# Moving the low parts of the odd hidden units from GpSimd to VectorE in a fused attention and expert kernel

**Trace summary.** How to read it: one execution, slowest core, us unless ns; L and a number is a source line. 1 busy time by engine, 2 the same in 40 slices (tenths; PEclk the granted TensorE clock), 3 DMA queues, 4 the chain that set the end, 5 groups by cost and what they waited for, 6 DMA issues and landing times.

```text
span 1321.4 us, 24162 instructions
## 1 busy us (share of the span) xinstructions
PE 1293.8 (98%) x8491; PEld 1196.3 (91%) x8491; DVE 1162.8 (88%) x2594; ACT 700.0 (53%) x1424; POOL 234.7 (18%) x179
## 2 busy tenths in 40 slices
PE   5799999999999999999999999999999999999998
PEld 4699999999999999999999999999999999999998
DVE  6898998989989898898989989899898988989865
ACT  4454564545546455554655645455554645546443
POOL 5221212111121121111112111121201211121011
PEclk9899999999999999999999999999999999999999
DMA  3555646556464566646556465564646566466444
GB/s 125 158 182 160 196 140 194 177 178 199 148 195 151 193 182 195 184 148 193 175 188 205 132 201 169 185 192 156 202 145 198 174 203 191 147 183 180 141 150 150
DMA packets 192089, 230.09 MB, mean 174 GB/s; under 512 B 40672, under 2 KB 141024, under 8 KB 191968
## 3 DMA queue, kind: packets, MB, share of 16 engines
q1 hardware_dynamic: 154160, 180.30, 44.6%
q10 hardware_dynamic: 37808, 48.24, 10.9%
HBM read 157.17 MB, written 71.30 MB: 173 GB/s over the span
## 4 chain that ended last, share of the span: by engine, by line
PE 92%; DVE 4%; DMA 2%; SPq 1%; issue 1%; ACT 0%; POOL 0%; DVEq 0%
PE ps L992 9%; PE ps L994 9%; PE ps L993 9%; PE ps_acc L1139 9%; PE ps_acc L1141 9%; PE ps_acc L1137 9%; PE ps L1116 8%; PE ps L1117 7%; PE ps L1118 7%; PE ps_acc L1073 5%; PE ps_acc L1075 5%; PE ps_acc L1074 5%; SPq L463 1%; DMA prob<-square_scratch 1%; DMA gates<-gate_scratch 1%
## 5 line engine op out<-in xcount | busy, mean ns | idle before, releaser
L578 POOL TENSOR_TENSOR h_lo<-hid,h_hi 128x512 fp32r<-128x512 f32 x128 | 179.0, 1399 | 954.4 <-ACT h_hi L592 954.4
L1141 PE MATMUL ps_acc<-dn_hi,h_lo 128*128 128x256 f32 x1024 | 289.6, 283 | 0.0
L1139 PE MATMUL ps_acc<-dn_lo,h_hi 128*128 128x256 f32 x1024 | 289.4, 283 | 0.0
L1137 PE MATMUL ps_acc<-dn_hi,h_hi 128*128 128x256 f32 x1024 | 289.1, 282 | 0.2 <-DVE h_lo L874 0.2
L592 ACT ACTIVATE h_hi<-hid 128x512 fp32r<-128x512 f32 x256 | 160.8, 628 | 143.9 <-DVE hid L868 82.3
L1137 PEld LDWEIGHTS ps_acc<-dn_hi,h_hi 128*128 128x128 f32 x1024 | 195.3, 191 | 8.0 <-DVE h_lo L874 0.8
L1139 PEld LDWEIGHTS ps_acc<-dn_lo,h_hi 128*128 128x128 f32 x1024 | 195.5, 191 | 6.2
L1141 PEld LDWEIGHTS ps_acc<-dn_hi,h_lo 128*128 128x128 f32 x1024 | 195.5, 191 | 0.0
L1073 PE MATMUL ps_acc<-v_hi,pt_hi 128*128 128x256 f32 x576 | 162.6, 282 | 0.3 <-DVE pt_lo L848 0.2
L1075 PE MATMUL ps_acc<-v_hi,pt_lo 128*128 128x256 f32 x576 | 162.6, 282 | 0.0
L1074 PE MATMUL ps_acc<-v_lo,pt_hi 128*128 128x256 f32 x576 | 162.6, 282 | 0.0
(11 more groups left out here) (125 smaller groups left out, 3123.7 us busy)
## 6 DMA issues: line engine op xcount, KB each, us to landing
gates<-gate_scratch SPq DMA_DIRECT2D x512, 128.0 KB, 3.4
out<-xres ACTq DMA_DIRECT2D x64, 256.0 KB, 4.6
xp<-in_xs ACTq DMA_DIRECT2D x15, 1024.0 KB, 6.1
square_scratch<-xp SPq DMA_DIRECT2D x30, 512.0 KB, 3.0
xp<-square_scratch SPq DMA_DIRECT2D x30, 512.0 KB, 5.1
xres<-in_x ACTq DMA_DIRECT2D x60, 256.0 KB, 4.2
square_scratch<-prob SPq DMA_DIRECT2D x16, 512.0 KB, 3.7
prob<-square_scratch SPq DMA_DIRECT2D x16, 512.0 KB, 6.1
```

What stands on the lines that cost most here:

```text
L578: nc.gpsimd.tensor_tensor(h_lo[:, 1], hid[:, 1], h_hi[:, 1].bitcast(F32), ALU.subtract).then_inc(h_low_odd, 1)
L1137: nc.tensor.matmul(to, hi, dn_hi[:, hc], start=opens and t == 0, stop=False, skip_group_check=True)
L1139: nc.tensor.matmul(to, hi, dn_lo[:, hc], start=False, stop=False, skip_group_check=True)
L1141: ins = nc.tensor.matmul(to, lo, dn_hi[:, hc], start=False, stop=closes, skip_group_check=True)
```

**Timings so far.**

| | before |
|---|---|
| time, median of 3 runs | 1324.02 us (1323.14 to 1324.96) |
| profiled execution: time, span | 1323.43 us, 1321.4 us |
| TensorE busy | 1293.8 us, 98% |
| VectorE busy | 1162.8 us, 88%, 2594 instructions |
| ScalarE busy | 700.0 us, 53% |
| GpSimd busy | 234.7 us, 18%, 179 instructions |
| odd low parts on GpSimd (line 578) | 128 of 1399 ns, 179.0 us |
| granted TensorE clock | 0.996 |

**Task.**

```python
xn = _layernorm(x)
# attention: q, k, v = xn @ Wq, xn @ Wk, xn @ Wv
scores = where(causal, q @ k.T / sqrt(256), -inf)
attn = softmax(scores) @ v
# experts: 16 of size 64, the best 4 by sigmoid(xn @ expert_sel.T), weights normalised
hidden = relu(einsum('btd,edh->bteh', xn, keys))
ffn = (einsum('bteh,ehv->btev', hidden, values)[chosen 4] * weight).sum(2)
out = x + attn + ffn
```

**Patch.** GpSimd's function for odd units goes. VectorE forms the low parts of all units, the odd ones at their place in the list of work, and signals the same semaphores as before.

```diff
-            def odd_unit_low(r, u):
-
-                pool.wait_ge(h_high, NU * r + u + 1)
-                nc.gpsimd.tensor_tensor(h_lo[:, 1], hid[:, 1], h_hi[:, 1].bitcast(F32),
-                                        ALU.subtract).then_inc(h_low_odd, 1)
-
             for step in WORK:
                 kind = step[0]
-                if kind == "L" and step[2] % 2:
-                    odd_unit_low(*step[1:])
-                elif kind == "M" and step[3] in (4, 8):
+                if kind == "M" and step[3] in (4, 8):
                     inverse_deviation(step[1], step[3] // 4 - 1)
@@
             def unit_low(r, u):
                 dve.wait_ge(h_high, NU * r + u + 1)
                 nc.vector.tensor_tensor(h_lo[:, u % 2], hid[:, u % 2], h_hi[:, u % 2].bitcast(F32),
-                                        ALU.subtract).then_inc(h_low, 1)
+                                        ALU.subtract).then_inc(h_low_odd if u % 2 else h_low, 1)
@@
-                elif kind == "L" and step[2] % 2 == 0:
+                elif kind == "L":
                     unit_low(*step[1:])
```

**Outcome.** Slower: a run takes 3.0% more time than it did.

The changed kernel takes 1363.78 us (1363.38 to 1366.75) against 1324.02 us: ratio 1.0305, 95% interval 1.0291 to 1.0319, so 39.8 us slower. The profiled execution took 1366.75 us, with a span of 1364.6 us and a granted clock of 0.992. It is the slowest of the four executions, and its span is 43.2 us longer than that of the profile before: 3.7 us of that lie ahead of the second row's first unit product, where TensorE's granted clock from 50 to 90 us was 0.91 against 1.00 before; 38.7 us lie in the 14 middle rows and 0.8 us in the last.

A forecast was written before the change was run, and what follows sets the result against it. The prediction took TensorE, busy 79.95 of 80 us, to bound the steady part; late low parts would cost 2.5 us per row, 35 us over 14 rows, taking 1322 us to 1357 us, range 1342 to 1368.

The forecast's parts named there:

- TensorE bounds the kernel; VectorE's total load fits: Steady part: TensorE busy 79.95 of 80 us; VectorE, at 72.41 before, still fits with the added subtractions.
- The product of unit 13 loses 0.9 us, and that of unit 15 starts 2.3 us late with that included: End of a row: unit 13's low part follows the expert choice, unit 15's both query low parts; TensorE waits about 2.3 us.
- 0.2 us at the product of unit 5, and all other spots have slack or a shorter gating ahead: Other odd low parts in VectorE's order: 0.2 us per row lost at unit 5, most others placed without loss.
- The first and the last row have more room: First and last row of the batch: other orders with more room, so only 14 rows count.
- 2.5 us per row, 14 rows, 35 us: Loss at the products of units 13, 15 and 5: 2.5 us per row, 35 us over 14 rows.
- 29 us come back from gating, and a few more: VectorE's gating from SBUF without GpSimd subtractions beside it: 128 x 0.22 = 29 us go, a few more elsewhere.
- The busy time of 75 to 76 us in 80: VectorE's busy time in the steady part after the change: about 75 to 76 of 80 us, which still fits.

**Why the prediction held, and where its steps missed.**

The prediction was 1357 us, 1342 to 1368; measured 1363.78 us. Unit 13 and unit 15 are two of the eight odd units of a row of the batch; a unit's product is TensorE's multiplication that reads its low part, gating is VectorE's instruction that applies the experts' weights to a unit, and a middle row is any but the first and the last.

**Main cause.** TensorE had no slack (79.95 of 80 us busy), and VectorE executes its instructions in the order of the program. Two of the eight odd low parts of a middle row came to stand behind other work of VectorE, so that their products began late: that of unit 13 behind the last step of the expert choice, that of unit 15 behind two low parts of the queries. With these two alone on VectorE the kernel took 1355.34 us against 1323.77 us; with all others there and these two back on GpSimd, 1330.56 us; with all on VectorE and only these two earlier in its order, 1332.00 us. So most of the loss lies in where two subtractions stand, not in that VectorE forms them. The Trainium skill's "PSUM — Partial Sum Buffer" (Engine vs sequencer instructions) calls VectorE's queue strictly first in, first out; the traces agree, as moving two list entries per row moved the starts of these subtractions and took 1363.78 us to 1332.00 us.

**TensorE bounds the kernel; VectorE's total load fits.** Right. VectorE kept up with the middle rows once three entries had been moved: 79.98 us per row against 79.97 by the median, with 511.78 us busy in 560 us, and 1326.62 us in all.

**The product of unit 13 loses 0.9 us, and that of unit 15 starts 2.3 us late with that included.** Right in kind and nearly in size: by the starts of the matmuls 0.66 + 0.11 = 0.77 us at unit 13 and 1.47 + 0.10 = 1.57 us more at unit 15, together 2.34 us.

**0.2 us at the product of unit 5, and all other spots have slack or a shorter gating ahead.** Wrong. In a middle row the product of unit 5 starts on time, with only its second matmul 0.04 us late. The step that failed was to take the spot of unit 3's low part for one with slack: VectorE stood 1.13 us there until ScalarE had rounded the unit, and through the low part of the probabilities, the exponential and the copy of a sum this reached a product of another chain, 0.4 us later. The forecast followed only the products that read a low part, and not what stands behind a waiting one. With this low part moved behind the transposition of the normed input as well, the kernel took 1326.62 us instead of 1332.00 us, and the row lost its 0.4 us. That the forecast's 0.2 us covered half of these 0.4 us was luck.

**The first and the last row have more room.** Only in part. The product of unit 5, on time in the middle rows, waits there in the changed kernel: 1.05 us in the first row and 0.46 us in the last, against 0.11 us in both before.

**2.5 us per row, 14 rows, 35 us.** A row took 82.77 us against 79.97, so 2.8 us and 39 us in all. On 1324 us the forecast's own 35 us make 1359 us; it started from 1322 us, as if something came back, and nothing did.

**29 us come back from gating, and a few more.** The mechanism was right and the size too small. Gating from SBUF gave back 116.6 - 86.4 = 30.2 us, as said, but 87.5 us of new low parts raised VectorE's busy time by only 21.8 us, so 65.7 us came back. Beside the gating these are, by groups, 13.2 us of one difference of the normed input (1569 to 744 ns, 16 times), 6.4 us of the norm (453 to 404 ns by the mean, 128 times), 3.4 us of the low parts of probabilities with 896 columns and 3.8 us of the difference in the expert choice; the other 8.7 us are spread over small groups and were not followed. TensorE gained nothing from it: even with all three waits removed the kernel took 1326.62 us. The busy time of 75 to 76 us in 80 that the forecast gave VectorE was 73.1 us (511.78 / 7) once TensorE no longer waited.

**What to carry to other kernels.**

Before an operation is moved to another engine, look up in the timeline when its consumer starts on the bottleneck engine, and place it in the new engine's order so that it ends before that; the sum of busy times (here 5.4 us per row against 7.6 us of idle time) tells nothing of it. In an engine that works in order, look also at what stands behind an operation that must wait: here a wait of 1.1 us for a rounded operand, which the product that reads the result did not feel, held up a different chain. Of the 8 places in a middle row 5 cost nothing to speak of here (0.04 us at one), and even with the other three moved the change bought no time (1326.62 us against 1323.77), since VectorE's time was not what TensorE waited for.

**What the runs showed of the hardware.**

A GpSimd subtraction holds up VectorE instructions beside it that read two operands from SBUF. In the timeline of the kernel before:

```profile
724.23 1.30 POOL L578 TENSOR_TENSOR h_lo<-hid,h_hi 128x512 fp32r<-128x512 f32 x1 [7.49 <-ACT h_hi L592]
724.47 1.60 DVE L868 SCALAR_TENSOR_TENSOR hid<-hid,gates 128x512 f32<-128x512 f32 x1
725.99 0.68 DVE L848 TENSOR_TENSOR pt_lo<-prob,pt_hi 128x512 fp32r<-128x512 f32 x1
```

VectorE's gating from SBUF lasts until 726.07, 0.54 us past the end of GpSimd's instruction at 725.53; alone it takes 0.68 us. So it was held for about the whole rest of the other one, not merely slowed. Of the 128 gatings from SBUF 31 overlapped such a subtraction; the 30 that began after it all ended 0.54 or 0.55 us behind its end. It goes the other way too: where a VectorE difference of 0.69 us had begun at 731.26, GpSimd's subtraction from 731.31 took 1.79 us instead of 1.30. The Trainium skill's "SBUF — State Buffer" (Who interferes with whom) has this as a rule: VectorE's second SBUF operand comes through a read port that GpSimd uses too, and whoever starts first holds it for the whole instruction. For VectorE instructions with two operands from SBUF the trace agrees in both directions. An addition with one operand from PSUM and one from SBUF kept its time: it took 684 ns in all 14 cases that began 0.1 us into a GpSimd subtraction, and ended before that did; a median of 692 ns in the 50 without one. But two operands from SBUF aren't the whole of it: the norm, which reads one tensor from SBUF and two scalars per partition, took 796 ns in the median of the 16 cases beside a subtraction and 404 ns in that of the other 112; no run tells why. Not expected was the amount: VectorE's time in the five groups named above fell by 57.0 us when the subtractions left GpSimd, against 87.5 us for forming the odd low parts itself.
